# Time mix with its norm two groups ahead, keys and values behind the output product, and a reciprocal by logarithm, exponent and one Newton step

## Chip, cores and metric

One core of a Trainium2 chip runs the whole program. The metric is the device time of one execution in microseconds (us). The kernel before takes 1728.13 us, the median of three runs (1724.84 to 1731.9).

## What is computed

The program is a two-layer network over 16 sequences of 256 tokens with 256 channels: time mix, a mixture of experts, attention, a second feed-forward network, each followed by a norm. Only the first part, the time mix, is touched:

```python
xn = layernorm(x) * ln_scale + ln_bias
prev = xn shifted by one token            # zeros ahead of the first
kx, vx, rx = (xn * mix + prev * (1 - mix) for mix in (mix_k, mix_v, mix_r))
k, v, r = kx @ Wk, vx @ Wv, sigmoid(rx @ Wr)
# over the tokens of a sequence, a, b running sums, p a running maximum:
q = max(k + time_first, p)
num = exp(p - q) * a + exp(k + time_first - q) * v
den = exp(p - q) * b + exp(k + time_first - q)
wkv = num / den
out = x + (r * wkv) @ Wo
x = layernorm(x + out)
```

## The kernel before

`time_mix_stage` (from line 118) works through eight groups of four token tiles (512 tokens, two sequences). Within a group channels lie on the partitions, as two halves of 512 tokens, so most instructions cover 128x1024. The matrix products are made from f16 halves: each operand is split into a high part, rounded by ScalarE (ACT) or GpSimd (POOL), and a low part, the rest. Every engine runs its own `body(i)` for each group, and semaphores with named steps order them (`Steps`, `wait`). `groups` runs group 0 and the last one apart and the others in a loop, one body per engine.

The work of a group by engine:

- **VectorE (DVE)**: `distance` (a scan for the running maximum `p` over decays and `k` in PSUM, then the distance `d`), statistics of the next group (`front_statistics`), `lead` (the lead's exponent), `end_sum` of the group before (residual and statistics), two small `inverse` steps, `state` (`c2v`, the scans for the sums `b` and `a`, and three products that end in the denominator less one, `fb`, and the numerator, `num`), and `result` (the reciprocal of `den`, the gate product, `y`).
- **ACT**: `exponents` (`c2`, `c1`, then the lead's `f`), the two square roots, `front_normalise`, `turned` (eviction of the transposed norm to `xn`), `split` (its f16 high part, `hi`), a copy that doubles and adds to `den`, `gates` (tanh), `end_normalise`, and the high part of `y` (`hi_y`).
- **TensorE (PE)**: `turn` (transposes), the projections `k`, `v`, `r` (24 matrix products each) and the output product (24 shorter ones). For group i+1 it does `turn`, `k`, `v`, then the output product of group i (step `wo`), then `r` of group i+1.
- **POOL**: beside the low parts of `xn` (`split`) and `y` (`split_y`), it converts the weights of the mixture of experts, eight parts a group (`weights(i, n)`: a cast to f16 and a subtraction, 128x372 each).
- **SyncE (SP)** issues the loads of those parts into two buffers in turn, part n as soon as part n-2 is converted. After part 4 it issues nine fills of `slots` and two of the accumulators, and only then part 5.

The order in which POOL takes its work is written out by hand: `split_y(i-1)`, parts 0 to 4, a wait for `num` of group i, `split(i+1)`, parts 5 to 7.

Of the kernel before, what the change touches and what calls it, by code (L numbers as in the profile page):

```python
# [117 lines left out]
def time_mix_stage(nc, k):  # L118
# [10 lines left out]
    with ExitStack() as ctx:  # L129
# [33 lines left out]
        f_vec = Steps(sem("front_vector"), ["stats", "mv", "rstd", "shift"])  # L163
        b_vec = Steps(sem("back_vector"), ["p", "d", "t", "c2v", "b", "a", "fb", "fa", "num", "rec", "gated", "y"])
        e_vec = Steps(sem("end_vector"), ["res", "stats", "mv", "rstd", "shift"])
        f_sca = Steps(sem("front_scalar"), ["std", "xhat", "xn", "hi"])
        s_sca = Steps(sem("start_scalar"), ["gate"])
        b_sca = Steps(sem("back_scalar"), ["over2", "c2", "over1", "c1", "f", "den", "hi_y"])
        e_sca = Steps(sem("end_scalar"), ["std", "out"])
        f_pen = Steps(sem("front_tensor"), ["xT", "k", "v", "r"])  # L170
        b_pen = Steps(sem("back_tensor"), ["wo"])
# [26 lines left out]
        def groups(eng, body):  # L198

            body(0, end=False)  # L200
            with eng.Fori(1, GROUPS - 1) as i:
                body(i)
            body(GROUPS - 1, front=False)

# [39 lines left out]
        def _(pool):  # L244
# [23 lines left out]

            def body(i, front=True, end=True):
                if end:  # L270
                    split_y(i - 1)
                for n in range(5):
                    weights(i, n)
                wait(pool, b_vec, i, "num")
                if front:
                    split(i + 1)
                for n in range(5, PARTS):
                    weights(i, n)
# [12 lines left out]
        @block.tensor  # L291
        def _(pe):
            for s in (f_pen, b_pen):
                s.start(pe)
            parts = [w[:, 0:C_MIX].rearrange("p (j a m h) -> p j a m h", j=3, a=2, m=KT)
                     for w in (k.l0_hi, k.l0_lo)]
            out_w = [w[:, C_MIX:C_TM].rearrange("p (m h) -> p m h", m=KT) for w in (k.l0_hi, k.l0_lo)]

            def turn(i):
                wait(pe, f_sca, i, "xhat")  # L300
                if not (isinstance(i, int) and i == 0):
                    wait(pe, e_vec, i - 2, "res")
                for m in range(KT):
                    for t in range(GROUP):
                        last = nc.tensor.transpose(ps[:, m, t * P:(t + 1) * P], xh[:, t, m * P:(m + 1) * P],
                                                   k.ident[:, :])
                last.then_inc(f_pen.sem, 1)

            def project(i, name):
                if name == "k":  # L310
                    wait(pe, f_pol, i, "lo")

                if name == "r":
                    wait(pe, s_sca, i - 1, "gate")
                else:
                    wait(pe, b_vec, i - 1, {"k": "d", "v": "num"}[name])
                for o in range(KT):
                    for a in range(2):
                        for m in range(KT):
                            last = split_matmul(  # L320
                                nc, ps[:, bank[name] + o, :].rearrange("p (s t) -> p s t", t=T),
                                [w[:, "kvr".index(name), a, m, o * P:(o + 1) * P] for w in parts],
                                [x[:, m, :, 1 - a:T + 1 - a] for x in (xhi, xlo)],
                                a == 0 and m == 0, a == 1 and m == KT - 1)
                last.then_inc(f_pen.sem, 1)

            def body(i, front=True, end=True):
                if front:
                    turn(i + 1)
                    project(i + 1, "k")  # L330
                    project(i + 1, "v")
                    wait(pe, f_sca, i + 1, "xn")
                wait(pe, b_pol, i, "lo_y")
                for t in range(GROUP):
                    for m in range(KT):
                        last = split_matmul(nc, ps[:, t // 2, (t % 2) * H:(t % 2 + 1) * H],
                                            [y[:, m, t * P:(t + 1) * P] for y in (yhi, ylo)],
                                            [w[:, m, :] for w in out_w], m == 0, m == KT - 1)
                last.then_inc(b_pen.sem, 1)
                if front:  # L340
                    project(i + 1, "r")

            pe.wait_ge(ident_loaded, 16)
            turn(0)
            pe.wait_ge(lo_done, 1)
            project(0, "k")
            pe.wait_ge(lo_done, 2)
            project(0, "v")
            project(0, "r")
            groups(pe, body)  # L350

        @block.scalar
        def _(act):
# [16 lines left out]
            def front_normalise(i):  # L370
                wait(act, f_pen, i - 1, "xT")
                normalise(i, 0, f_vec, f_sca, lambda t: xh[:, t, :], lambda t: xs(i, t))
# [4 lines left out]
            def turned(i):  # L377
                wait(act, f_pen, i, "xT")
                wait(act, f_pol, i - 1, "lo")
# [21 lines left out]
            def exponents(i):  # L401
                wait(act, b_vec, i, "d")
                by_half = [d[:, m, :, :].rearrange("p s t -> p (s t)") for m in range(KT)]
                for name, out, scale, edge in (("c2", c2, -1.0, k.decay), ("c1", c1, 1.0, k.less_decay)):
# [4 lines left out]
                    wait(act, b_sca, i, "over" + name[1])  # L409
                    nc.scalar.activation(out[:, :], out[:, :], ACT.Exp, scale=-1.0).then_inc(b_sca.sem, 1)  # L410
                wait(act, b_vec, i, "t")
                nc.scalar.activation(f[:, :], f[:, :], ACT.Exp, scale=-1.0).then_inc(b_sca.sem, 1)

            def body(i, front=True, end=True):
                exponents(i)
                if front:
                    root(i + 1, 0, f_vec, f_sca)
                if end:
                    root(i - 1, 1, e_vec, e_sca)
                if front:  # L420
                    front_normalise(i + 1)
                    turned(i + 1)
                    split(i + 1)
                wait(act, b_vec, i, "fb")

                nc.scalar.activation(c2[:, :], c2[:, :], ACT.Copy, scale=2.0, bias=2.0).then_inc(b_sca.sem, 1)
                gates(i)
                if end:
                    end_normalise(i - 1)
                wait(act, b_vec, i, "y")  # L430
                wait(act, b_pen, i - 1, "wo")
                nc.scalar.activation(yhi[:, :, :].rearrange("p m t -> p (m t)"), y[:, :], ACT.Copy)\
                    .then_inc(b_sca.sem, 1)

            act.wait_ge(edges, 1)
# [10 lines left out]
            act.wait_ge(scaled, 2)  # L446
            nc.scalar.activation(k.l0_hi[:, FIRST:], full[:, FIRST:], ACT.Copy).then_inc(hi_done, 1)
            nc.scalar.activation(k.less_decay[:, :], k.vecs[:, 12:14], ACT.Exp).then_inc(decay_done, 1)
            groups(act, body)
# [4 lines left out]
        def _(dve):  # L454
# [53 lines left out]

            def state(i):
                wait(dve, b_sca, i, "c2")  # L510
# [5 lines left out]
                wait(dve, b_vec, i, "c2v")  # L516
                scan(a_new, c1[:, :], c2v[:, :], 0.0, ALU.mult, ALU.add).then_inc(b_vec.sem, 1)
                wait(dve, b_sca, i, "f")
                wait(dve, b_vec, i, "b")
# [6 lines left out]
            def result(i):  # L526
                wait(dve, b_sca, i, "den")
                nc.vector.reciprocal(c2[:, :], c2[:, :]).then_inc(b_vec.sem, 1)
                wait(dve, s_sca, i, "gate")
                wait(dve, b_vec, i, "num")  # L530
                nc.vector.scalar_tensor_tensor(out=f[:, :], in0=gate[:, :], scalar=1.0, in1=f[:, :],
                                               op0=ALU.add, op1=ALU.mult).then_inc(b_vec.sem, 1)
                wait(dve, b_vec, i, "gated")
                nc.vector.tensor_tensor(y[:, :], f[:, :], c2[:, :], ALU.mult).then_inc(b_vec.sem, 1)

            def body(i, front=True, end=True):
                distance(i)
                if front:
                    front_statistics(i + 1)
                lead(i)  # L540
                if end:
                    end_sum(i - 1)
                if front:
                    inverse(i + 1, 0, f_vec, f_sca)
                if end:
                    inverse(i - 1, 1, e_vec, e_sca)
                state(i)
                result(i)
# [19 lines left out]
            for n, part in enumerate((slice(0, FIRST), slice(FIRST, C_L0))):  # L568
                dve.wait_ge(hi_done, n + 1)
                nc.vector.tensor_tensor(k.l0_lo[:, part], full[:, part], k.l0_hi[:, part], ALU.subtract)\  # L570
                    .then_inc(lo_done, 1)
            dve.wait_ge(edges, 1)
            dve.wait_ge(decay_done, 1)
# [8 lines left out]
            dve.wait_ge(edges, 4)  # L582
            dve.wait_ge(other_x, 64)
            groups(dve, body)
# [1801 lines left out]
```

## Time and profile before

| | us |
|---|---|
| median of three runs | 1728.13 |
| the profiled execution, its time | 1727.4 |
| the profiled execution, its span | 1724.7 |
| DVE busy over the span | 1128.4 (65%) |
| PE busy over the span | 1402.2 (81%) |
| POOL busy over the span | 850.1 (49%) |
| ACT busy over the span | 773.8 (45%) |

The span is measured by the hardware profiler on the one core; the execution's time holds 2.7 us around it. Busy times cover all stages, and stages have different limits, so the time-mix stage, which ends at about 287 us, has to be read by itself: its instructions in order of time, engine by engine, and what ended each wait.

### The profile page before, as it was taken

How to read it: one execution, taken by the hardware profiler on the slowest of the kernel's cores; microseconds unless marked ns; L12 is line 12 of the kernel's file. 1: busy time of each engine (PE TensorE's matmuls, PEld its weight loads, DVE VectorE, ACT ScalarE, POOL GpSimd, SP SyncE). 2: the span in 40 equal slices, each digit the busy share in tenths (PEclk: the TensorE clock that was granted, in tenths of full speed). 3: DMA queues.
4: the chain of work that ended last, by engine and by line, in shares of the span. 5: the costliest groups of instructions: out<-in, count | busy, mean ns of one | idle time of the engine just before them, and what ended most of it. 6: DMA issues, size and time to landing. Idle time of an engine off the chain costs nothing. (4 is left out here: it accounts for less than half of the span.)

```text
span 1724.7 us, 36319 instructions
## 1 busy us (share of the span) xinstructions
PE 1402.2 (81%) x10450; PEld 915.4 (53%) x10451; DVE 1128.4 (65%) x2622; ACT 773.8 (45%) x1562; POOL 850.1 (49%) x742
## 2 busy tenths in 40 slices
PE   5675772449999899999991588888798996999997
PEld 2332331427777677777770355555465563666664
DVE  5989984575656477777773676677666664455554
ACT  5566452324444355555552334443545442343443
POOL 2554642435555478878783166566575762000000
PEclk9787885579999999999995799999999997999999
DMA  8446452003223378888785400200000000000000
GB/s 253 149 152 203 135 184 90 1 25 109 106 104 108 124 130 146 143 139 146 140 139 155 128 2 1 75 1 1 2 1 2 1 1 1 5 22 12 12 24 25
DMA packets 100257, 137.73 MB, mean 80 GB/s; under 512 B 10704, under 2 KB 82768, under 8 KB 99792
## 3 DMA queue, kind: packets, MB, share of 16 engines
q1 hardware_dynamic: 73296, 98.81, 18.6%
q0 software_dynamic: 26880, 37.83, 12.5%
q8 instruction: 51, 0.84, 0.2%
q14 instruction: 30, 0.25, 0.0%
HBM read 59.42 MB, written 77.18 MB: 79 GB/s over the span
## 5 line engine op out<-in xcount | busy, mean ns | idle before, releaser
L1651 POOL TENSOR_TENSOR moe_lo<-moe_lo,moe_hi 128x512 f32<-128x512 f32 x192 | 253.1, 1335 | 182.7 <-ACT moe_lo L1846 180.8
L1327 POOL DMA_INDIRECT acc<-ex_y,ex_token x144 | 224.0, 1556 | 68.5 <-issue 44.2
L1846 ACT ACTIVATE moe_lo<-ps 128x512 f32<-128x512 f32 x192 | 114.4, 598 | 177.2 <-PE ps L1762 175.4
L1897 DVE TENSOR_REDUCE at_top<-ps 128x2 f32<-128x512 f32 (+1 forms) x204 | 130.4, 681 | 69.0 <-PE ps L1716 67.0
L997 POOL DMA_INDIRECT slots<-sh_rows,sh_slot x128 | 124.6, 974 | 94.8 <-DVE sh_slot L1123 62.1
L1757 PE MATMUL ps<-at_q,moe_hi 128*128 128x512 f16 x384 | 119.0, 392 | 26.6 <-ACT moe_lo L1846 17.4
L113 PE MATMUL ps<-tm_xhi,l_hi 128*128 128x512 f16 x192 | 79.8, 415 | 65.6 <-POOL tm_xlo L259 60.7
L2091 POOL COPY ff_xc<-x 128x1024 f32 x9 | 10.3, 1142 | 219.6 <-PE ps L2104 210.4
L1352 ACT ACTIVATE ex_sil<-ps 128x176 f32<-128x176 f32 x146 | 46.4, 318 | 151.1 <-PE ps L115 151.1
L113 PE MATMUL ps<-ff_xhi,l_hi 128*128 128x512 f16 x256 | 98.0, 383 | 2.4 <-DVE ff_xlo L2185 2.4
L114 PE MATMUL ps<-ff_xhi,l_lo 128*128 128x512 f16 x256 | 98.0, 383 | 0.0
L115 PE MATMUL ps<-ff_xlo,l_hi 128*128 128x512 f16 x256 | 97.9, 382 | 0.0
L2220 DVE TENSOR_TENSOR moe_lo<-moe_hi,ps 128x512 f32<-128x512 f32 x64 | 43.7, 683 | 80.3 <-ACT moe_hi L2164 80.3
L1400 DVE TENSOR_TENSOR ex_hlo<-ps,ex_hhi 128x256 f16<-128x256 f32 x145 | 61.6, 425 | 50.8 <-ACT ex_hhi L1357 50.1
L113 PE MATMUL ps<-moe_hi,ex_xt 128*128 x292 | 92.3, 316 | 0.1
L114 PE MATMUL ps<-moe_hi,ex_xt 128*128 x292 | 91.8, 314 | 0.0
L115 PE MATMUL ps<-moe_lo,ex_xt 128*128 x292 | 91.7, 314 | 0.0
L1140 DVE SCALAR_TENSOR_TENSOR sh_hid<-sh_sil,gate,ps 128x176 f32<-128x176 f32 x128 | 50.6, 395 | 61.3 <-ACT sh_sil L1089 59.9
L1346 ACT ACTIVATE ex_xt<-ps 128x512 f16<-128x512 f32 x147 | 87.0, 592 | 7.4 <-PE ps L1255 7.2
L1762 PEld LDWEIGHTS ps<-at_shift,moe_hi 128*128 128x128 bf16 x768 | 61.2, 101 | 48.3 <-issue 5.3
L1713 PE MATMUL ps<-at_cst 128*128 128x256 bf16 (+1 forms) x204 | 65.9, 323 | 24.1 <-DVE at_top L1897 13.3
L113 PE MATMUL ps<-moe_hi,sh_xhi 128*128 128x352 f16 x256 | 80.7, 315 | 1.0 <-DVE sh_xlo L1114 1.0
(303 smaller groups left out, 4409.0 us busy)
## 6 DMA issues: line engine op xcount, KB each, us to landing
ex_rows<-slots SPq DMA_DIRECT2D x150, 144.5 KB
slots<-x SPq DMA_DIRECT2D x72, 289.0 KB, 4.7
tm_wraw<-in_moe SPq DMA_DIRECT2D x64, 186.0 KB, 2.4
acc<-x SPq DMA_DIRECT2D x16, 512.0 KB, 5.4
moe_lo<-acc SPq DMA_DIRECT2D x8, 1024.0 KB, 6.8
acc<-x SPq DMA_DIRECT2D x35, 128.0 KB, 7.8
moe_hi<-acc SPq DMA_DIRECT2D x4, 1024.0 KB, 10.4
out<-x SPq DMA_DIRECT2D x8, 512.0 KB, 2.9
```

The lines of the kernel that those rows point to most:

```text
L113: nc.tensor.matmul(out, stationary[0], moving[0], start=first, stop=False, skip_group_check=True)
L114: nc.tensor.matmul(out, stationary[1], moving[0], start=False, stop=False, skip_group_check=True)
L115: return nc.tensor.matmul(out, stationary[0], moving[1], start=False, stop=last, skip_group_check=True)
L997: nc.gpsimd.indirect_dma_start(k.d_slots, bass.IndirectOffsetOnAxis(slot[:, u, j:j + 1], 0), rows[:, u, :], None).then_inc(scattered[q], 16)
L1327: nc.gpsimd.indirect_dma_start(k.d_acc[s % ACCS], bass.IndirectOffsetOnAxis(token[:, s:s + 1], 0), y[:, s % YRING, :], None, compute_op=AL ...
L1346: nc.scalar.activation(xt[:, par, :, :, :].rearrange("p a m t -> p (a m t)"), ps[:, par, :], ACT.Copy).then_inc(x_copied.sem, 1)
L1400: nc.vector.tensor_tensor(hlo[:, par, :], ps[:, 4 + par, 0:EXPERT_BLOCKS * P], hhi[:, par, :], ALU.subtract).then_inc(h_lo.sem, 1)
L1651: nc.gpsimd.tensor_tensor(pr[:, v % RING_P, :], ex[:, v % RING_E, :], bias[:, g, t - kt, :, :].rearrange("p r n -> p (r n)"), ALU.mult)\
L1713: nc.tensor.matmul(out[:, :, nk - P:nk], eye, mask.unsqueeze(1).broadcast_to([P, heads, P]), start=True, stop=False, skip_group_check=True)
L1757: nc.tensor.matmul(out.rearrange("p (r n) -> p r n", r=REP), keys[e][:, g, kt * P:(kt + 1) * P], q[:, :, t * P:(t + 1) * P], start=e == 0, ...
L1846: nc.scalar.activation(ex[:, v % RING_E, :], ps[:, 3 + v % 2, :], ACT.Exp, scale=SCALE)\
L1897: nc.vector.tensor_reduce(top[:, t, g, r0:r0 + heads], ps[:, 1 + u % 2, :].rearrange("p (r n) -> p r n", r=heads), AX_X, ALU.max).then_inc ...
```

## The change

- The reciprocal of `den` on DVE is taken out, and with it ACT's copy to `den`. ACT makes a first value from the logarithm of `den` and the exponent of its negative (steps `log`, `seed`, written to `c1`), and DVE makes one Newton step from it: `near` = den x seed, `rec` = (near - 2) x seed, and `y` with a factor of -0.5.
- The norm of a group is prepared two groups ahead instead of one: `front_statistics(i + 2)`, the root, `inverse` and `front_normalise(i + 2)`, with those of group 1 ahead of the groups.
- PE does `turn(i + 1)`, `r` of group i, the output product of group i-1, then `k` and `v` of group i+1; `turn` has a semaphore of its own. The last output product follows the groups.
- On DVE `end_sum(i - 1)` stands between the two sums (`sums`) and the three products (`state`); the inverses follow these.
- On ACT the eviction and split of the next group's norm lie between the exponents, and the gate ahead of the roots.
- On POOL `split(i + 1)` follows part 3 and no longer waits for `num`.
- The loop covers groups 1 to 5; groups 6 and 7 are written out.

```diff
-        b_sca = Steps(sem("back_scalar"), ["over2", "c2", "over1", "c1", "f", "den", "hi_y"])
+        b_sca = Steps(sem("back_scalar"), ["over2", "c2", "over1", "c1", "f", "log", "seed", "hi_y"])
...
-            with eng.Fori(1, GROUPS - 1) as i:
+            with eng.Fori(1, GROUPS - 2) as i:
                 body(i)
-            body(GROUPS - 1, front=False)
+            body(GROUPS - 2, second=False)
+            body(GROUPS - 1, front=False, second=False)
...
                 if end:
                     split_y(i - 1)
-                for n in range(5):
+                for n in range(4):
                     weights(i, n)
-                wait(pool, b_vec, i, "num")
                 if front:
                     split(i + 1)
-                for n in range(5, PARTS):
+                for n in range(4, PARTS):
                     weights(i, n)
...
-                if not (isinstance(i, int) and i == 0):
-                    wait(pe, e_vec, i - 2, "res")
+                if not (isinstance(i, int) and i < 2):
+                    wait(pe, e_vec, i - 3, "res")
...
+            def body(i, front=True, second=True, end=True):
                 if front:
-                    project(i + 1, "r")
+                    turn(i + 1)
+                project(i, "r")
+                if front and end:
+                    wait(pe, f_sca, i + 1, "xn")
+                if end:
+                    output(i - 1)
+                if front:
+                    project(i + 1, "k")
+                    project(i + 1, "v")
...
+            def first_reciprocal(i):
                 wait(act, b_vec, i, "fb")
-
-                nc.scalar.activation(c2[:, :], c2[:, :], ACT.Copy, scale=2.0, bias=2.0).then_inc(b_sca.sem, 1)
...
+                nc.scalar.activation(c1[:, :], c2[:, :], ACT.Ln, bias=1.0).then_inc(b_sca.sem, 1)
+                wait(act, b_sca, i, "log")
+                nc.scalar.activation(c1[:, :], c1[:, :], ACT.Exp, scale=-1.0).then_inc(b_sca.sem, 1)
...
+            def body(i, front=True, second=True, end=True):
+                exponents(i)
+                if front:
+                    turned(i + 1)
+                lead_exponent(i)
+                if front:
+                    split(i + 1)
+                gates(i)
+                if second:
+                    root(i + 2, 0, f_vec, f_sca)
+                if end:
+                    root(i - 1, 1, e_vec, e_sca)
+                first_reciprocal(i)
+                if end:
+                    end_normalise(i - 1)
+                if second:
+                    front_normalise(i + 2)
+                round_y(i)
...
+            root(1, 0, f_vec, f_sca)
+            front_normalise(1)
...
             def result(i):
-                wait(dve, b_sca, i, "den")
-                nc.vector.reciprocal(c2[:, :], c2[:, :]).then_inc(b_vec.sem, 1)
                 wait(dve, s_sca, i, "gate")
                 wait(dve, b_vec, i, "num")
                 nc.vector.scalar_tensor_tensor(out=f[:, :], in0=gate[:, :], scalar=1.0, in1=f[:, :],
                                                op0=ALU.add, op1=ALU.mult).then_inc(b_vec.sem, 1)
-                wait(dve, b_vec, i, "gated")
-                nc.vector.tensor_tensor(y[:, :], f[:, :], c2[:, :], ALU.mult).then_inc(b_vec.sem, 1)
...
+                wait(dve, b_sca, i, "seed")
+                nc.vector.scalar_tensor_tensor(out=c2[:, :], in0=c2[:, :], scalar=1.0, in1=c1[:, :],
+                                               op0=ALU.add, op1=ALU.mult).then_inc(b_vec.sem, 1)
+                wait(dve, b_vec, i, "near")
+                nc.vector.scalar_tensor_tensor(out=c2[:, :], in0=c2[:, :], scalar=-2.0, in1=c1[:, :],
+                                               op0=ALU.add, op1=ALU.mult).then_inc(b_vec.sem, 1)
+                wait(dve, b_vec, i, "rec")
+                nc.vector.scalar_tensor_tensor(out=y[:, :], in0=c2[:, :], scalar=-0.5, in1=f[:, :],
+                                               op0=ALU.mult, op1=ALU.mult).then_inc(b_vec.sem, 1)
+
+            def body(i, front=True, second=True, end=True):
                 distance(i)
-                if front:
-                    front_statistics(i + 1)
                 lead(i)
+                if second:
+                    front_statistics(i + 2)
+                sums(i)
                 if end:
                     end_sum(i - 1)
-                if front:
-                    inverse(i + 1, 0, f_vec, f_sca)
+                state(i)
+                if second:
+                    inverse(i + 2, 0, f_vec, f_sca)
                 if end:
                     inverse(i - 1, 1, e_vec, e_sca)
-                state(i)
                 result(i)
...
+            dve.wait_ge(other_x, 64)
+            front_statistics(1)
+            inverse(1, 0, f_vec, f_sca)
```

## Rows read from the trace of the kernel before

**Rows 1.** Stretch, length, then each engine's busy us (instructions), PE clock, DMA share, GB/s.

```profile
55.26:242.00 186.74, 127.11 (x620) 63.16 (x619) 169.37 (x210) 110.41 (x151) 99.57 (x108) 0.83 0.52 168
```

**Rows 2.** DVE in order of time: start, us, instruction, out<-in [idle before <-releaser].

```profile
24.96 2.29 DVE L491 TENSOR_TENSOR_SCAN tm_pmax<-tm_decays,ps 128x1024 f32<-128x1024 f32 x1 [3.63 <-PE ps L115]
...
117.41 2.29 DVE L491 TENSOR_TENSOR_SCAN tm_pmax<-tm_decays,ps 128x1024 f32<-128x1024 f32 x1 [0.59 <-PE ps L115]
...
125.46 1.28 DVE L482 SCALAR_TENSOR_TENSOR tm_res<-x,ps 128x512 f32<-128x512 f32 x2 [1.67 <-PE ps L115]
...
131.20 2.28 DVE L491 TENSOR_TENSOR_SCAN tm_bsum<-tm_c 128x1024 f32<-128x1024 f32 x1
...
139.09 6.54 DVE L528 RECIPROCAL tm_c<-tm_c 128x1024 f32<-128x1024 f32 x1
145.55 1.16 DVE L531 SCALAR_TENSOR_TENSOR tm_f<-tm_gate,tm_f 128x1024 f32<-128x1024 f32 x1
146.74 1.39 DVE L534 TENSOR_TENSOR tm_c2v<-tm_f,tm_c 128x1024 f32<-128x1024 f32 x1
148.43 2.29 DVE L491 TENSOR_TENSOR_SCAN tm_pmax<-tm_decays,ps 128x1024 f32<-128x1024 f32 x1 [0.30 <-PE ps L115]
```

**Rows 3.** Waits, 55 to 243 us: who for whom, us in total, times, longest.

```profile
POOL tm_xlo L259 <- DVE tm_f L524: 55.3, 6, 10.2
...
POOL moe_lo L267 <- POOL moe_hi L265: 7.8, 48, 0.2
```

**Rows 4.** POOL in order of time, last group (parts 0, 2, 5, 7, `split_y`).

```profile
245.16 0.49 POOL L265 CAST moe_hi<-tm_wraw 128x372 f16<-128x372 f32 x1
...
249.81 0.90 POOL L267 TENSOR_TENSOR moe_lo<-tm_wraw,moe_hi 128x372 f16<-128x372 f32 x1
...
264.28 0.49 POOL L265 CAST moe_hi<-tm_wraw 128x372 f16<-128x372 f32 x1 [9.36 <-DMA tm_wraw<-in_moe]
...
268.85 0.89 POOL L267 TENSOR_TENSOR moe_lo<-tm_wraw,moe_hi 128x372 f16<-128x372 f32 x1
273.92 2.12 POOL L283 TENSOR_TENSOR tm_ylo<-tm_c2v,tm_yhi 128x1024 f16<-128x1024 f32 x1 [4.19 <-ACT tm_yhi L432]
```

**Rows 5.** SP's DMA issues in order of time, last group.

```profile
251.40 6.35 SPq L236 DMA_DIRECT2D slots<-x  x9
```

**Rows 6.** POOL in order of time around the end of a looped group.

```profile
145.84 1.21 POOL L265 CAST moe_hi<-tm_wraw 128x372 f32 x1 [1.30 <-DMA tm_wraw<-in_moe]
147.22 1.67 POOL L267 TENSOR_TENSOR moe_lo<-tm_wraw,moe_hi 128x372 f32 x1 [0.16 <-POOL moe_hi L265]
149.30 2.13 POOL L283 TENSOR_TENSOR tm_ylo<-tm_c2v,tm_yhi 128x1024 f16<-128x1024 f32 x1 [0.41 <-ACT tm_yhi L432]
```

**Rows 7.** DVE and POOL in order of time, router stage.

```profile
348.90 1.33 DVE L820 TENSOR_TENSOR_SCAN l_hi<-rt_restart,l_lo 128x512 f32<-128x512 f32 x1
349.06 2.12 POOL L698 TENSOR_TENSOR l_lo<-l_hi 128x512 f16<-128x512 f32 x1 [6.74 <-ACT l_hi L764]
350.27 1.46 DVE L829 TENSOR_TENSOR l_hi<-l_hi,l_lo 128x512 f32<-128x512 f32 x1
```

**Rows 8.** Line 698's instructions: ns min/median/max, first and last start.

```profile
L698 POOL TENSOR_TENSOR l_lo<-l_hi x4: 1147/1598/2125, 349.1 to 354.3; 128x512 f16<-128x512 f32 x4
```

**Rows 9.** ACT in order of time, the group from 117.41 on.

```profile
124.67 1.06 ACT L410 ACTIVATE tm_c<-tm_c 128x1024 f32<-128x1024 f32 x1
...
126.69 1.28 ACT L359 ACT_TABLE_LOAD   x1
...
132.58 1.45 ACT L381 ACTIVATE tm_xn<-ps,vecs 128x512 f32<-128x512 f32 x2 [1.26 <-PE ps L305]
```

**Rows 10.** PE in order of time, first product of `k` in a looped group.

```profile
141.70 0.60 PE L113 MATMUL ps<-tm_xhi,l_hi 128*128 128x512 f16 x1 [9.16 <-POOL tm_xlo L259]
```

**Rows 11.** SP in order of time, the last load of x; its time to landing.

```profile
9.31 2.23 SPq L208 DMA_DIRECT2D x<-in_x  x1
...
DMA to landing us min/median/max: 10.7/10.7/10.7
```

More of the change, by code:

```diff
@@ L163, in time_mix_stage @@
         f_vec = Steps(sem("front_vector"), ["stats", "mv", "rstd", "shift"])
-        b_vec = Steps(sem("back_vector"), ["p", "d", "t", "c2v", "b", "a", "fb", "fa", "num", "rec", "gated", "y"])
+        b_vec = Steps(sem("back_vector"), ["p", "d", "t", "c2v", "b", "a", "fb", "fa", "num", "gated", "near", "rec", "y"])
         e_vec = Steps(sem("end_vector"), ["res", "stats", "mv", "rstd", "shift"])
@@ L167, in time_mix_stage @@
         s_sca = Steps(sem("start_scalar"), ["gate"])
-        b_sca = Steps(sem("back_scalar"), ["over2", "c2", "over1", "c1", "f", "den", "hi_y"])
+        b_sca = Steps(sem("back_scalar"), ["over2", "c2", "over1", "c1", "f", "log", "seed", "hi_y"])
         e_sca = Steps(sem("end_scalar"), ["std", "out"])
-        f_pen = Steps(sem("front_tensor"), ["xT", "k", "v", "r"])
+        f_turn = Steps(sem("front_turned"), ["xT"])
+        f_pen = Steps(sem("front_tensor"), ["k", "v", "r"])
         b_pen = Steps(sem("back_tensor"), ["wo"])
@@ L267, in weights @@
                 nc.gpsimd.tensor_tensor(wlo, wraw[:, n % 2, :], whi, ALU.subtract).then_inc(w_pol.sem, 1)
-            def body(i, front=True, end=True):
+            def body(i, front=True, second=True, end=True):
                 if end:
                     split_y(i - 1)
-                for n in range(5):
+                for n in range(4):
                     weights(i, n)
-                wait(pool, b_vec, i, "num")
                 if front:
                     split(i + 1)
-                for n in range(5, PARTS):
+                for n in range(4, PARTS):
                     weights(i, n)
@@ L292, in _ @@
         def _(pe):
-            for s in (f_pen, b_pen):
+            for s in (f_turn, f_pen, b_pen):
                 s.start(pe)
@@ L306, in turn @@
                                                    k.ident[:, :])
-                last.then_inc(f_pen.sem, 1)
+                last.then_inc(f_turn.sem, 1)
             def project(i, name):
@@ L325, in project, with output @@
                 last.then_inc(f_pen.sem, 1)
-            def body(i, front=True, end=True):
-                if front:
[L329 to L332, printed above, removed]
+            def output(i):
                 wait(pe, b_pol, i, "lo_y")
@@ L348, in _ @@
             project(0, "v")
-            project(0, "r")
             groups(pe, body)
+            output(GROUPS - 1)
         @block.scalar
@@ L370, in front_normalise @@
             def front_normalise(i):
-                wait(act, f_pen, i - 1, "xT")
+                wait(act, f_turn, i - 1, "xT")
                 normalise(i, 0, f_vec, f_sca, lambda t: xh[:, t, :], lambda t: xs(i, t))
@@ L377, in turned @@
             def turned(i):
-                wait(act, f_pen, i, "xT")
+                wait(act, f_turn, i, "xT")
                 wait(act, f_pol, i - 1, "lo")
@@ L410, in exponents, with lead_exponent, round_y @@
                     nc.scalar.activation(out[:, :], out[:, :], ACT.Exp, scale=-1.0).then_inc(b_sca.sem, 1)
+            def lead_exponent(i):
                 wait(act, b_vec, i, "t")
                 nc.scalar.activation(f[:, :], f[:, :], ACT.Exp, scale=-1.0).then_inc(b_sca.sem, 1)
-            def body(i, front=True, end=True):
-                exponents(i)
-                if front:
[L417 to L423, printed above, removed]
+            def first_reciprocal(i):
                 wait(act, b_vec, i, "fb")
-                nc.scalar.activation(c2[:, :], c2[:, :], ACT.Copy, scale=2.0, bias=2.0).then_inc(b_sca.sem, 1)
-                gates(i)
-                if end:
-                    end_normalise(i - 1)
+                nc.scalar.activation(c1[:, :], c2[:, :], ACT.Ln, bias=1.0).then_inc(b_sca.sem, 1)
+                wait(act, b_sca, i, "log")
+                nc.scalar.activation(c1[:, :], c1[:, :], ACT.Exp, scale=-1.0).then_inc(b_sca.sem, 1)
+            def round_y(i):
                 wait(act, b_vec, i, "y")
@@ L507, in lead, with sums @@
                 last.then_inc(b_vec.sem, 1)
-            def state(i):
+            def sums(i):
                 wait(dve, b_sca, i, "c2")
@@ L517, in state @@
                 scan(a_new, c1[:, :], c2v[:, :], 0.0, ALU.mult, ALU.add).then_inc(b_vec.sem, 1)
+            def state(i):
                 wait(dve, b_sca, i, "f")
@@ L532, in result, with body @@
                                                op0=ALU.add, op1=ALU.mult).then_inc(b_vec.sem, 1)
-                wait(dve, b_vec, i, "gated")
-                nc.vector.tensor_tensor(y[:, :], f[:, :], c2[:, :], ALU.mult).then_inc(b_vec.sem, 1)
-            def body(i, front=True, end=True):
+                wait(dve, b_sca, i, "seed")
[7 more added lines that the diff above has]
+                                               op0=ALU.mult, op1=ALU.mult).then_inc(b_vec.sem, 1)
+            def body(i, front=True, second=True, end=True):
                 distance(i)
-                if front:
-                    front_statistics(i + 1)
                 lead(i)
+                if second:
+                    front_statistics(i + 2)
+                sums(i)
                 if end:
                     end_sum(i - 1)
-                if front:
-                    inverse(i + 1, 0, f_vec, f_sca)
+                state(i)
+                if second:
+                    inverse(i + 2, 0, f_vec, f_sca)
                 if end:
                     inverse(i - 1, 1, e_vec, e_sca)
-                state(i)
                 result(i)
@@ L582, in _ @@
             dve.wait_ge(edges, 4)
-            dve.wait_ge(other_x, 64)
             groups(dve, body)
```

## The prediction

> **What bounds the kernel now.** The change touches only the first stage, time mix, about 287 of the 1724.7 us span; the rest is the same code. I read first the busy times of the stretch from the second group to the last output product [rows 1]: VectorE (DVE) is busy 169.4 of 186.7 us, GpSimd (POOL) 99.6, ScalarE (ACT) 110.4, TensorE (PE) 127.1. DVE sets the pace. Then its order of time in one group [rows 2]: the first scan starts at 117.41 and again at 148.43, a period of 31.0 us, with two short waits for PE (1.67 and 0.30). 6.5 us of it are one instruction, the reciprocal over 128x1024 (139.09 to 145.55).
>
> Then I asked what would be late next. POOL waited 55.3 us over six groups for the numerator (`num`) ahead of `split` [rows 3]; that wait is taken out, and it has hidden two things. The first is the chain of POOL and the load queue. In the last group POOL does no `split`, and from the cast of part 0 to that of part 5 there are 19.1 us all the same (245.16 to 264.28) [rows 4]: behind the load of part 4 SP issues nine fills, 6.35 us [rows 5], and two accumulator fills, and only then part 5. The subtraction of part 7 starts at 268.85 and takes as long as that of part 2 (0.90), so it ends at 269.74 [rows 4]: eight parts take 24.6 us, with no wait for another engine's result. In the looped groups each subtraction also waits 0.16 for its cast (48 times, 7.8 us) [rows 3]; I add 0.1 for each of the four parts on the chain: 25.0. `split_y` adds 2.1 [rows 6]. **POOL's loop is 27.0 us a group** (26.7 where unrolled), only 4.0 under the 31.0 of now.
>
> The second is that DVE and POOL hold each other up. At 145.84 a POOL cast falls under the gate product, whose inputs lie both in SBUF [rows 6, 2]: it takes 1.21 us, a cast alone 0.49 [rows 4], and ends 0.3 after that pass. The next pass starts at 146.74 and takes 1.39 where the gate product takes 1.16; the subtraction that starts at 147.22 ends 0.8 after it, 1.67 in all [rows 2, 6]. They take turns, one instruction each. `split_y` beside the first scan, which reads PSUM, is not held (2.13) [rows 6]. Do scans that read SBUF alone hold POOL? In this stage POOL is idle under them. The router stage shows it: a scan of 512 starts at 348.90 and takes 1.33, a subtraction that starts at 349.06 takes 2.12 where the quickest of its line takes 1.15, and ends as late as if it had waited for the scan; the DVE pass behind, at 350.27, takes 1.46 and so ends 0.55 after that subtraction [rows 7, 8]. They do.
>
> The Trainium skill, "GPSIMD Engine Reference", section "8. Key points", says that GpSimd shares its SBUF interfaces with VectorE and contends with VectorE instructions that have two SBUF inputs. That speaks against this change, which adds such passes and lets POOL run beside them: by the rule both sums and the four passes hold POOL and the time is the forecast's, and if only the passes seen in this stage did, it would be that of the first rival. The router's scan agrees with the rule.
>
> **The change part by part.** DVE. The reciprocal goes, 6.5 us [rows 2]. `near` and `rec` come, and `y` becomes a scalar_tensor_tensor: each 1.16, 1.19 from start to start, by the gate product (145.55 to 146.74) [rows 2]; net two passes, 2.4. With the waits for PE gone (2.0) DVE would need 31.0 - 6.5 + 2.4 - 2.0 = 25.0, and 25.5 with a wait for `c1`: ACT's second exponent starts at 124.67 and takes 1.06 [rows 9], so `c1` is there 8.3 after the first scan's start. The statistics cost the same; only their group is another.
>
> ACT. The copy of `den` goes, Ln and Exp over 128x1024 come. No row has a Ln; the nearest is the exponent of this shape, 1.06 [rows 9]. I take that; at the least a quarter of it, at most twice. A table load is 1.28 [rows 9]; there are two a group, I count three (root, logarithm, exponent), between two and four. From the denominator to the seed that is 1.06 + 1.28 + 1.06 = 3.4, hidden by what DVE does meanwhile: two products, four small inverses, the gate product, 4.5 by the same rows' lengths. If that cover is gone, `near` waits by the difference. Dropping the copy gains nothing while ACT waits anyway.
>
> PE. `k` and `v` of group i+1 stand behind the output product, `r` at the front. New wait: `xn(i+1)`, with the output product, `k` and `v` queued behind it; it comes 9.8 us after the first scan's start (8.3 and the evictions, 1.45 [rows 9]). The output is needed when the second sum ends, 12.8 at the earliest: hidden. `k` took 6.4 us after an idle stretch of 9.2 (141.70 to about 148.1, where DVE's scan follows) [rows 10, 2]; that is what I take again.
>
> POOL's new wait, `hi(i+1)`, is met about 11.9 after the first scan's start (`xn`, then two casts' lengths on ACT); parts 4 to 7 are queued behind it. `split` and part 4 lie in the 8 us in which POOL waits for part 5 anyway, and cost nothing. No DMA is added, but SP's issues hang on POOL's parts: the fills start when part 2 is done.
>
> **A group in the new order**, from S, the start of `split_y`. `split_y` to 2.1; part 0 to 3.6; DVE's `c2v`, which waits for `split_y`, 2.2 to 3.3; the `b` sum waits for part 0's subtraction, 3.6 to 5.8; the cast of part 1 waits for it, to 6.1; the `a` sum 6.1 to 8.3; part 1's subtraction to 9.1; part 2 to 10.6. Undisturbed, part 2 would end at 7.9 (5.55 after part 0's start [rows 4], and 0.2): **2.7 us of turns**. Part 5 comes 13.6 behind part 2 (250.71 to 264.28), at 24.2, and part 7 ends at 29.7 [rows 4]. DVE: residual and statistics (3.2, from 125.46 on) to 11.5, three products with `split` between them to 17.4, inverses to 18.4, four passes to 23.3, so clear of parts 5 to 7. The next first scan starts at 23.3, its `c2v` could start at 30 and waits for the next `split_y`. So the loop is 27.0 + 2.7 = **29.7 us**, set by POOL and its loads, with DVE waiting.
>
> **The start.** The statistics of group 1 move ahead of group 0: the last load of x is issued at 9.31 and lands 10.7 later [rows 11], DVE is free at about 20.3. Statistics 1.9, root and inverse 0.8, normalising 2.1, a table load and less_decay 1.5, the decays 1.1: first scan at 27.7 instead of 24.96 [rows 2]. Group 0 has no end part: 8.3 to `c1`, sums and products 7.9 (131.20 to 139.09 [rows 2]), inverse 0.6, four passes 4.8, and 3.8 of turns, 25.4: `y` at 53.1, and POOL free for `split_y(0)` at 54.6. Two us either way.
>
> **The sum.** Loops: the first 29.8 (few turns under the sums, but parts 5 and 6 under the four passes), the second 31.2 (part 2 hit by both sums, 4.2), three of 29.7, two unrolled ones of 29.3: 208.7. `split_y(7)` starts at 54.6 + 208.7 = 263.3 instead of 273.92 [rows 4]; what follows is as before. 10.6 off 1727.4, the profiled execution (1724.7 and 2.7 around it; 0.7 under the median 1728.1): **1717 us**.
>
> **Rivals.** (1) *Turns cost little*: if parts 1 and 2 slip between the sums, the loops are 27.0 and 26.7: `split_y(7)` at 54.6 + 188.4 = 243, 31 us off, **1696**. For it: DVE's order isn't fixed against POOL's; against it: `c2v` waits for `split_y`, so both start together. Chance 0.2. (2) *DVE stays the bound*: it needs the fills to hold part 5 less than now; 25.5 a group, `y(7)` at 53.1 + 7 x 25.5 = 231.6, `split_y(7)` 1.2 later, 41 us off, **1686**. Chance 0.05. (3) *The four passes fall on parts 5 to 7*: each of the two instructions of part 5 waits out a pass (1.1), part 6 adds 1.3 beyond the load of part 7: 3.5 a loop. It decides once the gate product starts after S + 21 instead of 18.4, say behind a late output product, a slow `k` or a late seed. In all loops but the first: 54.6 + 29.8 + 4 x 33.2 + 2 x 32.8 = 282.8, 8.9 later than now, **1736**. For it: the room is only 0.9 us; against it: a pass that slips waits less for `split_y`. Chance 0.17. (4) *The change doesn't free DVE*: `near` waits for a late seed (a fourth table load, a slow logarithm) about as long as the reciprocal took, **1727**; against it stands a room of 1.1 us and more. Chance 0.08.
>
> **How the numbers follow.** The forecast has 0.5, spread over loops of 29 to 30.4, 1712 to 1722. About 0.5% (8.6 us) is what a measurement of this kernel can tell from no change. Faster than 1719.5: rivals 1 and 2 and 0.6 of the forecast's, 0.55; slower than 1736.8: under half of rival 3 and what I haven't drawn, 0.1; between: 0.35. The range leaves out rival 2 and the upper half of rival 3: 1695 to 1736.
>
> **What would show it.** Right: first scans 29 to 30 us apart, `c2v` waiting for `split_y`, parts 1 and 2 at 1 to 2 us an instruction, POOL's longest wait ahead of part 5. Wrong: first scans 25 to 27 apart, DVE waiting ahead of `near` or for PE, or `near`, `rec` and `y` far from 1.2.

## The result, and the profile after

The changed kernel takes 1721.18 us, median of six runs (1719.19 to 1723.07), against 1728.49 for the kernel before beside it: a ratio of 0.9955, 95% interval 0.9937 to 0.9972. It is 7.3 us faster, where 10.6 had been forecast. That is 0.45%, clear of the noise, but it falls just inside the 0.5% that the prediction took for no change: in the range, and in the band that had been given 0.35, not in the faster one that had 0.55. The profiled execution took 1720.74 us, its span is 1718.9.

The whole gain is made in the time mix. The last `split_y` starts at 267.05 instead of 273.92 [rows 4], 6.9 us earlier, and the span of the profiled execution is 5.8 shorter.

VectorE in one looped group (start, us, instruction, [idle before <-releaser]):

```profile
79.80 2.28 DVE L511 TENSOR_TENSOR_SCAN tm_pmax<-tm_decays,ps 128x1024 f32<-128x1024 f32 x1
...
87.86 1.22 DVE L533 TENSOR_TENSOR tm_c2v<-tm_c,ps 128x1024 f32<-128x1024 f32 x1 [1.76 <-POOL tm_ylo L284]
89.00 2.40 DVE L511 TENSOR_TENSOR_SCAN tm_bsum<-tm_c 128x1024 f32<-128x1024 f32 x1
91.32 2.51 DVE L511 TENSOR_TENSOR_SCAN tm_pmax<-tm_c,tm_c2v 128x1024 f32<-128x1024 f32 x1
...
103.88 1.91 DVE L554 SCALAR_TENSOR_TENSOR tm_c<-tm_c 128x1024 f32<-128x1024 f32 x1
105.83 1.23 DVE L557 SCALAR_TENSOR_TENSOR tm_c<-tm_c 128x1024 f32<-128x1024 f32 x1
107.09 1.22 DVE L560 SCALAR_TENSOR_TENSOR tm_c2v<-tm_c,tm_f 128x1024 f32<-128x1024 f32 x1
...
110.50 2.29 DVE L511 TENSOR_TENSOR_SCAN tm_pmax<-tm_decays,ps 128x1024 f32<-128x1024 f32 x1 [2.19 <-PE ps L115]
```

The reciprocal of 6.54 us is gone [rows 2]; `near`, `rec` and `y` stand in its place. VectorE now waits, 1.76 us for `split_y` and 2.19 for `k`; in the group of before it waited 1.67 and 0.30, for PE alone [rows 2]. GpSimd in the same group, from one `split_y` to the next, and then the end of the last group:

```profile
85.62 2.13 POOL L284 TENSOR_TENSOR tm_ylo<-tm_c2v,tm_yhi 128x1024 f16<-128x1024 f32 x1
...
89.19 2.49 POOL L267 CAST moe_hi<-tm_wraw 128x372 f32 x1
91.85 2.67 POOL L269 TENSOR_TENSOR moe_lo<-tm_wraw,moe_hi 128x372 f32 x1 [0.16 <-POOL moe_hi L267]
...
95.11 0.89 POOL L269 TENSOR_TENSOR moe_lo<-tm_wraw,moe_hi 128x372 f32 x1 [0.16 <-POOL moe_hi L267]
...
110.69 0.49 POOL L267 CAST moe_hi<-tm_wraw 128x372 f32 x1 [5.98 <-DMA tm_wraw<-in_moe]
...
116.44 2.13 POOL L284 TENSOR_TENSOR tm_ylo<-tm_c2v,tm_yhi 128x1024 f16<-128x1024 f32 x1
...
261.55 0.49 POOL L267 CAST moe_hi<-tm_wraw 128x372 f16<-128x372 f32 x1 [7.99 <-DMA tm_wraw<-in_moe]
...
267.05 2.12 POOL L284 TENSOR_TENSOR tm_ylo<-tm_c2v,tm_yhi 128x1024 f16<-128x1024 f32 x1
```

Both `split_y` start without a wait, right behind part 7. The loop from 85.62 to 116.44 is GpSimd's: `split_y`, parts 0 to 2 with part 1 stretched under the two sums, part 3, `split` and part 4, then a wait for the load of part 5. What that wait is for stands in SyncE's issues of this group:

```profile
94.68 1.82 SPq L232 DMA_DIRECT2D tm_wraw<-in_moe  x2
96.69 6.26 SPq L238 DMA_DIRECT2D slots<-x  x9
103.16 1.32 SPq L242 DMA_DIRECT2D acc<-x  x2
104.84 2.13 SPq L232 DMA_DIRECT2D tm_wraw<-in_moe  x2
```

Part 5's load is issued at 104.84, behind nine fills and two accumulator fills, and has landed when GpSimd goes on at 110.69. So it costs twice: 8.8 us pass between the end of part 2 and its issue, and it takes 5.85 us to land, where the median load from 60 to 240 us takes 2.4. The list of waits (us in total, times, longest, from 55 to 268 us) says the same:

```profile
POOL moe_hi L267 <- DMA tm_wraw<-in_moe: 57.1, 21, 8.0
...
DVE tm_c2v L533 <- POOL tm_ylo L284: 10.8, 5, 4.2
...
DVE tm_pmax L511 <- PE ps L115: 8.7, 4, 2.3
```

So the wait of GpSimd for the numerator (55.3 us over six groups, [rows 3]) was exchanged for waits of GpSimd for loads, and the engine that set the pace, VectorE, now waits for GpSimd.

### The profile page after: what moved, and what is told of

Same layout as the page of the kernel before. It is cut to its first block and busy times, and to the rows that moved or that the text cites. A ratio compares the mean times of both kernels' runs of the same rounds, so it can differ in the third digit from the quotient of the medians.

```text
span 1718.9 us, 36258 instructions
## 1 busy us (share of the span) xinstructions
PE 1403.0 (82%) x10449; PEld 915.6 (53%) x10451; DVE 1111.2 (65%) x2630; ACT 790.5 (46%) x1578; POOL 886.4 (52%) x742
## 5 line engine op out<-in xcount | busy, mean ns | idle before, releaser
L267 POOL CAST moe_hi<-tm_wraw 128x372 f32 (+1 forms) x64 | 55.3, 864 | 67.7 <-DMA tm_wraw<-in_moe 67.7
## 6 DMA issues: line engine op xcount, KB each, us to landing
moe_hi<-acc SPq DMA_DIRECT2D x4, 1024.0 KB, 10.6
```

## The experiments

The change ran beside the kernel before at 1728.49 us, the next four kernels of the table beside it at 1726.24, the last four at 1725.77; so kernels of different batches are best compared by their ratios. "Loop" is the mean distance of the eight starts of `split_y`: the last less the first, by seven, in one profiled execution each. The profiled execution of the kernel before has 31.1, ((273.92 - 56.01) / 7). The edits are shown without their semaphore steps.

| run | loop, us | last `split_y` | median, us | ratio to before, interval |
|---|---|---|---|---|
| the change | 30.3 | 267.05 | 1721.18 | 0.9955 (0.9937 to 0.9972) |
| new order, reciprocal back | 30.7 | 273.94 | 1725.88 | 1.0002 (0.9991 to 1.0013) |
| Newton step alone | 30.7 | 271.12 | 1725.01 | 0.9989 (0.9978 to 1.0001) |
| two more passes | 30.9 | 273.75 | 1747.4 | 1.0106 (1.0087 to 1.0126) |
| fills spread | 27.4 | 247.26 | 1703.78 | 0.9865 (0.9845 to 0.9886) |
| spread, reciprocal back | 31.8 | 280.46 | 1732.82 | 1.0043 (1.0028 to 1.0058) |
| spread, order of before | 30.8 | 271.15 | 1726.09 | 1.0002 (0.9989 to 1.0015) |
| two tiny passes | 29.9 | 264.95 | 1738.12 | 1.0069 (1.0054 to 1.0085) |
| split a part earlier | 29.9 | 265.96 | 1719.53 | 0.9955 (0.9940 to 0.9971) |

**New order, the reciprocal back on VectorE**; a small exponent keeps ACT's table loads as they were.

```diff
-                nc.scalar.activation(c1[:, :], c2[:, :], ACT.Ln, bias=1.0)
-                nc.scalar.activation(c1[:, :], c1[:, :], ACT.Exp, scale=-1.0)
+                nc.scalar.activation(c2[:, :], c2[:, :], ACT.Copy, scale=2.0, bias=2.0)
...
...
+                nc.vector.reciprocal(c2[:, :], c2[:, :])
+                nc.vector.tensor_tensor(y[:, :], f[:, :], c2[:, :], ALU.mult)
```

> The changed kernel with DVE's reciprocal and ACT's copy of den back in place of logarithm, exponent and Newton step (a small exponent of two columns keeps the table load where it was); everything else stays in the new order. Theory: POOL and its loads set the loop of 30.3 us, DVE idles 2.1 us for k and 1.1 to 1.9 us for split_y in a group, so the 4.1 us that DVE gets more (6.5 less two passes of 1.2) are nearly hidden: 0 to 1 us a group, 1720 to 1728. Rival, DVE sets the loop: 8 x 4.1 = 33 us more, 1754.

It came out equal to the kernel before: the new order by itself brings nothing. The time is the one that the theory gave, but not for its reason: GpSimd and its loads don't set this loop. VectorE is the bound again, but for 7.3 us in six groups in which it waits for the output product, and GpSimd waits for `y` ahead of `split_y`, which it didn't in the changed kernel. GpSimd, and VectorE ahead of it, in order of time:

```profile
121.69 2.13 POOL L285 TENSOR_TENSOR tm_ylo<-tm_c2v,tm_yhi 128x1024 f16<-128x1024 f32 x1 [3.28 <-ACT tm_yhi L431]
```
```profile
112.72 6.55 DVE L554 RECIPROCAL tm_c<-tm_c 128x1024 f32<-128x1024 f32 x1
119.30 1.22 DVE L556 TENSOR_TENSOR tm_c2v<-tm_f,tm_c 128x1024 f32<-128x1024 f32 x1
120.44 2.28 DVE L511 TENSOR_TENSOR_SCAN tm_pmax<-tm_decays,ps 128x1024 f32<-128x1024 f32 x1
```

**The Newton step alone, in the order of before**: `near`, `rec` and `y` as in the change.

```diff
-                nc.scalar.activation(c2[:, :], c2[:, :], ACT.Copy, scale=2.0, bias=2.0)
+                nc.scalar.activation(c1[:, :], c2[:, :], ACT.Ln, bias=1.0)
+                nc.scalar.activation(c1[:, :], c1[:, :], ACT.Exp, scale=-1.0)
...
-                nc.vector.reciprocal(c2[:, :], c2[:, :])
...
```

> The kernel before with only the reciprocal replaced by logarithm, exponent and the Newton step; order, look-ahead and POOL's wait for num stay. Theory: in the kernel before, num is followed by split (2.1) and k (6.4), and DVE's next scan waited 0.3 us for k; without the reciprocal the scan waits for k instead, the period stays within 1 us of 31.0, and parts 5 to 7 fall under the four passes: 1720 to 1732. Rival, DVE's work alone sets the time: 4.1 us a group, 33 off, 1695.

0.1% less, and the interval takes in no change, as the theory had it. The list of waits (55 to 268 us) shows why: GpSimd still waits for the numerator ahead of `split`, PE waits for `split`, and VectorE for the keys that PE makes of it, 7.8 us in seven groups.

```profile
PE ps L113 <- POOL tm_xlo L259: 52.9, 6, 9.2
POOL tm_xlo L259 <- DVE tm_f L526: 51.9, 6, 9.3
...
DVE tm_pmax L493 <- PE ps L115: 7.8, 7, 1.5
```

Neither half gains anything clear of the noise alone; each leaves a loop of 30.7.

**Two more passes on VectorE in the changed kernel**, a subtraction and an addition of 128x1024 that cancel (up to rounding), each with a PSUM input: if VectorE has room, they cost little.

```diff
                 nc.vector.tensor_tensor(f[:, :], f[:, :], v_ps, ALU.add)
+                nc.vector.tensor_tensor(f[:, :], f[:, :], v_ps, ALU.subtract)
+                nc.vector.tensor_tensor(f[:, :], f[:, :], v_ps, ALU.add)
```

> The changed kernel with two more passes of DVE ahead of num, both reading PSUM (v subtracted and added again), 2.3 us a group. Theory: DVE has 3 us of idle time in a loop set by POOL and its loads, so nothing to 1 us a group: 1720 to 1728. Rival, DVE sets the loop: 8 x 2.3 = 18 us more, 1739.

Both missed. In the stage it costs 6.7 us (273.75 for 267.05), 2.6 of them ahead of the first `split_y`: the room was smaller than the passes, since they push the four last passes onto parts 6 and 7. GpSimd waits again for `y`:

```profile
120.62 2.13 POOL L284 TENSOR_TENSOR tm_ylo<-tm_c2v,tm_yhi 128x1024 f16<-128x1024 f32 x1 [2.25 <-ACT tm_yhi L431]
```

But the kernel is 26 us slower than the changed one, and the rest lies in the experts' loop, whose code wasn't touched: from its first `ex_hid` weight load to the last it takes 327.6 us (604.2 to 931.8) instead of 304.5 (596.1 to 900.6). That was looked into with the tiny passes, below.

**The fills spread over the eight parts in the changed kernel**: the same eleven transfers, one or two behind each part's load.

```diff
-                    if n == 4:
-                        for m in range(FILLS):
...
+                    fills = FILLS + ACCS - 1
+                    for m in range(n * fills // PARTS, (n + 1) * fills // PARTS):
+                        if m < FILLS:
...
```

> The changed kernel with SP's nine fills and two accumulator fills of a group spread over the eight parts, one or two behind each load, instead of all behind part 4. Theory: POOL's wait of 5 to 6 us ahead of part 5 shrinks to about 1, POOL's loop falls under DVE's 25.5 us and the turns (2 to 3), so first scans stand 27 to 28.5 us apart: 1697 to 1708. Rival, DVE or k sets the loop already: no change, 1721. Rival, the amount of fills counts and not their place (DMA): no change either, and parts wait 1 to 2 us more each.

As the theory had it, and the quickest kernel of all: 22 us under the kernel before beside it, and 17 under the change by the medians (16 by the ratios). The longest wait of GpSimd for a load is 1.5 us instead of 8.0, and VectorE runs almost without a gap, first scans 27.7 us apart. Waits of GpSimd (55 to 268 us), and VectorE from one first scan to the next:

```profile
POOL moe_hi L267 <- DMA tm_wraw<-in_moe: 20.2, 16, 1.5
```
```profile
81.36 2.27 DVE L511 TENSOR_TENSOR_SCAN tm_pmax<-tm_decays,ps 128x1024 f32<-128x1024 f32 x1
...
84.93 1.79 DVE L524 TENSOR_SCALAR tm_f<-tm_d,vecs 128x512 f32<-128x512 f32 x2
...
109.09 2.27 DVE L511 TENSOR_TENSOR_SCAN tm_pmax<-tm_decays,ps 128x1024 f32<-128x1024 f32 x1
```

VectorE's busy time in six such groups, 54.42 to 218.95, is 159.1 of 164.5 us. It is the bound once more, now with the turns (GpSimd and VectorE holding each other up) in its own passes: `lead` takes 1.79 here and 0.88 in the changed kernel's group from 79.80.

**The fills spread and the reciprocal back.**

> The new order with SyncE's eleven fills spread over a group's eight parts, and the division as it was (VectorE's reciprocal of 6.5 us, a copy on ScalarE). Theory: with the fills in their old place the reciprocal's removal is worth 31.0 less 30.3 us a group, because the loads behind the fills end at 30.3; with the fills spread it is worth 31.0 less 27.6. So with the reciprocal back VectorE bounds the group at 31 us again, as in the run with the reciprocal back alone: first scans 30.5 to 31.5 us apart, 1721 to 1729 us. Rival (the fills' place alone makes the 20 us of the spread version, and the division none): scans 27.5 to 28.5 apart, 1700 to 1710.

The rival falls, and the theory's number was too low by 4 us. VectorE bounds the loop, but at 31.8, not at the 30.7 of the reciprocal with the fills in their old place. With the loads early, GpSimd works beside passes that it had been waiting under. Over six groups VectorE is busy 179.4 us (56.92 to 249.02), where it is 172.9 without the spread (57.53 to 243.47), and its idle time is the same (12.7 and 13.0). The largest piece of the 6.5 us is the product of the lead and the second sum (`fa`); its row from the lists of VectorE's instructions by line (57 to 243 us; busy us, mean ns), here and without the spread:

```profile
L544 DVE TENSOR_TENSOR tm_f<-tm_f,tm_pmax 128x1024 f32<-128x1024 f32 x6 | 10.7, 1781 | 0.0
```
```profile
L544 DVE TENSOR_TENSOR tm_f<-tm_f,tm_pmax 128x1024 f32<-128x1024 f32 x6 | 7.3, 1217 | 0.0
```

So the reciprocal's removal is worth 4.7 us by the medians (1725.88 to 1721.18; 8 by the ratios) with the fills in a block, and 29.0 (1732.82 to 1703.78; 31 by the ratios) with them spread.

**The fills spread in the kernel before.**

> The kernel before with its fills spread over the eight parts and nothing else. Theory: before, a group is bound by the way from VectorE's numerator over GpSimd's split to the keys, and the loads have time: groups keep 30.9 us, no wait of GpSimd for weight loads over 2 us, 1721 to 1729 us. Rival (the loads behind the fills already held the old order): groups of 28 to 29 us, 1703 to 1712.

Nothing gained, as the theory had it: GpSimd still waits for the numerator, up to 8.5 us, and no more than 1.4 us for any load. Of the orders tried, the place of the fills costs time only in the one where GpSimd sets the loop.

```profile
POOL tm_xlo L259 <- DVE tm_f L524: 50.2, 6, 8.5
POOL moe_hi L265 <- DMA tm_wraw<-in_moe: 29.5, 28, 1.4
```

**Two tiny passes**: the instructions of the run with two more passes, at 128x2 on data that nobody reads.

```diff
+                nc.vector.tensor_tensor(tiny[:, :], k.vecs[:, 0:2], k.vecs[:, 2:4], ALU.add)
+                nc.vector.tensor_tensor(tiny[:, :], k.vecs[:, 0:2], k.vecs[:, 2:4], ALU.add)
                 nc.vector.tensor_tensor(f[:, :], f[:, :], v_ps, ALU.add)
```

> The new order with two VectorE additions of 128x2 where the run with two more passes had two of 128x1024: the same instructions and waits, but no time (some 0.1 us each). Theory (that run's 20 us outside the stage come from the length of VectorE's program, which moves the expert loop against the fetches of instructions): VectorE again stands 3 to 5 us at an instruction that waits for nothing, every 55 us of the expert loop, the instruction queue moves some 20 packets more, and the time is 1736 to 1748 us with groups of 30 to 31 us. Rival (they come from the stage's time or its changed rounding): no such stands, 1718 to 1724 us.

As the theory had it. The stage is 2.1 us quicker than in the changed kernel, and the whole kernel 17 us slower by the medians (20 by the ratios): the experts' loop takes 322.7 us (593.9 to 916.6). Waits of VectorE (590 to 930 us), one of the four places where it stands in order of time, and the instruction queue's packets, first here and then in the changed kernel:

```profile
DVE ex_picked L1417 <- issue: 14.0, 4, 3.9
...
DVE ex_hid L1429 <- issue: 8.1, 4, 2.4
```
```profile
755.85 0.23 DVE L1417 SCALAR_TENSOR_TENSOR ex_picked<-ex_rows,own 128x16 f32<-128x16 f32 x1 [3.38 <-issue]
...
758.71 0.40 DVE L1429 SCALAR_TENSOR_TENSOR ex_hid<-ex_sil,ex_weight,ps 128x176 f32<-128x176 f32 x1 [2.42 <-issue]
```
```profile
q14 instruction: 50, 0.41, 0.1%
```
```profile
q14 instruction: 31, 0.25, 0.1%
```

VectorE stands at 700, 756, 811 and 865 us, each time at the same two lines and for no engine or transfer, 14.0 and 8.1 us in all, where the loop is 18.2 us longer. The run with two more passes shows the same pair (14.8 and 7.6 us, four times each, 50 packets). In all other kernels here the queue's packets are 30 or 31, and these stands are missing. So that run's cost outside the stage came from the two instructions being there, and not from their time or their rounding.

**`split` ahead of part 3 instead of part 4.**

```diff
-                for n in range(4):
+                for n in range(3):
                     weights(i, n)
                 if front:
                     split(i + 1)
-                for n in range(4, PARTS):
+                for n in range(3, PARTS):
```

> The new order with GpSimd's split of the next group's normalised tokens ahead of its part 3 instead of part 4, so that the keys come about 2 us earlier and VectorE's wait of 2.1 us for them goes. Theory (the loop is set by split_y, parts 0 to 2, the fills and the loads behind them; the wait for the keys is paid back in the wait of the product for split_y): first scans 1 to 2 us earlier within their group, the product's wait for split_y longer by as much, loops 30 to 31 us, 1718 to 1724 us. Rival (the wait for the keys is part of the loop): six times 2.1 us less, 1706 to 1712.

As the theory had it: the same time as the change. VectorE doesn't wait for the keys ahead of the first scan any more, and waits longer for `split_y` (17.1 us where it was 10.8; waits of VectorE, 55 to 268 us). The loop is 29.9 where it was 30.3, so of the 2 us of late keys hardly more than 0.4 was part of it.

```profile
DVE tm_c2v L533 <- POOL tm_ylo L284: 17.1, 5, 5.4
```

## Why the prediction was right, and where it was not

**What bounds the kernel next.** The prediction held that behind VectorE's 31.0 us stood a loop of GpSimd and the load queue only 1.3 lower. Shown: `split_y` follows part 7 without a gap, `c2v` waits for it, and with the block of fills dissolved the loop falls from 30.3 to 27.4. Rivals 1, 2 and 4 fall with that: the turns are there, VectorE isn't the bound, and no wait of `near` for the seed stands in the list of waits.

**The turns** were sized well. Part 2 was to end 10.6 us behind the start of `split_y` and ends 10.4 behind it (96.00 less 85.62): a cast of 0.49 took 2.49 under the first sum, a subtraction of 0.89 took 2.67 under the second. The sign "parts 1 and 2 at 1 to 2 us an instruction" doesn't fit this: part 1 takes 2.5 and 2.7, part 2 is undisturbed, as the prediction's own working has it. Nor do the first scans stand 29 to 30 apart; in the looped groups it is 30.6 to 30.9. The price of the turns was not measured by an experiment of its own. The Trainium skill, "SBUF — State Buffer", section "🔬 SBUF: two separate sides", says that of a GpSimd instruction that reads SBUF and a VectorE instruction with two SBUF inputs, the one that starts first holds the shared ports for its whole length; for a VectorE instruction in a two-port mode it says the same. The trace agrees: each of the two GpSimd instructions ends 0.3 to 0.7 us after its sum. Where the prediction was narrow is that it counted passes with two inputs alone: here the decays' copies at the start, with one input, are held too (1.69 us, below, where they take 0.76 in the kernel before, at 20.44, with GpSimd idle).

**The load behind the fills** is the step that missed most: "Part 5 comes 13.6 behind part 2". In the looped groups it comes 13.6 to 14.7 behind, and over all seven loops these stretches sum to 99.0 us, where seven times 13.6 is 95.2. Up to its issue all goes as in the last group (8.8 us from the end of part 2, 8.9 in the last group); but the load issued at 104.84 lands after 5.85 us, where in the last group it took 4.83 (256.72 to 261.55). The 13.6 had been read in one group, the last. Why the landing varies stays open: in the run with the earlier `split`, four of the five looped groups have 13.4 to 13.7. The loops sum to 211.9 (267.05 less 55.17) instead of 208.7: 3.8 us from this term, 0.6 given back by the others. These 3.2 us are most of the 3.7 by which the last `split_y` came late, and the rest is the start.

**The start**: first scan at 28.93, forecast 27.7. The decays were put at 1.1 and took 2.2 (26.71 to 28.93); their copies took 1.69 of it beside GpSimd's first parts (VectorE and GpSimd in order of time):

```profile
27.07 1.69 DVE L608 COPY tm_decays<-decay 128x512 f32<-128x512 f32 x2
```
```profile
26.96 0.49 POOL L267 CAST moe_hi<-tm_wraw 128x372 f16<-128x372 f32 x1
27.53 0.95 POOL L269 TENSOR_TENSOR moe_lo<-tm_wraw,moe_hi 128x372 f16<-128x372 f32 x1
```

`split_y(0)` was only 0.6 later than forecast (55.17 for 54.6).

**`k`** was taken at 6.4 us again, and "the next first scan starts at 23.3" without a wait. That step failed: `k` took 8.0 and the scan waited 2.19. TensorE had been idle for 10.2 us, its granted clock is at the lower level (0.50, 1.2 GHz) from 98 to 107, and twelve products go by at 0.43 us before the thirteenth goes at the upper one; before, it was six, after 9.16 us of idle time [rows 10]. TensorE in order of time, and then the first product at the upper level in the kernel before:

```profile
102.50 0.61 PE L113 MATMUL ps<-tm_xhi,l_hi 128*128 128x512 f16 x1 [10.21 <-POOL tm_xlo L261]
102.90 0.63 PE L114 MATMUL ps<-tm_xhi,l_lo 128*128 128x512 f16 x1
...
107.60 0.49 PE L113 MATMUL ps<-tm_xhi,l_hi 128*128 128x512 f16 x1
```
```profile
144.23 0.48 PE L113 MATMUL ps<-tm_xhi,l_hi 128*128 128x512 f16 x1
```

It cost next to nothing, as the run with the earlier `split` shows, because `c2v` waits for `split_y` behind it.

**ACT** went as counted: three table loads a group, the logarithm at 1.06 like the exponent, the seed in time (ACT in order of time):

```profile
70.76 1.28 ACT L424 ACT_TABLE_LOAD   x1
72.06 1.06 ACT L424 ACTIVATE tm_c<-tm_c 128x1024 f32<-128x1024 f32 x1
73.13 1.28 ACT L426 ACT_TABLE_LOAD   x1
74.42 1.06 ACT L426 ACTIVATE tm_c<-tm_c 128x1024 f32<-128x1024 f32 x1
```

**Rival 3**, four passes on parts 5 to 7, did not come about in the change: `y` ends at 108.3, 22.7 behind `split_y`, and part 5 starts 2.4 later. Two passes more brought a part of it: they put the four on parts 6 and 7, of which three instructions took 1.74, 1.14 and 1.67 us, and the loop became 31.4 (120.62 to 152.04). Part 5 was not hit there, so the rival's loop of 33.2 was not put to the test.

## What to carry to other kernels

When the busiest engine is relieved, first time the loop of every other engine without the wait that the change takes out: here one of 30.3 us stood behind the 31.1, and of a reciprocal of 6.5 us a group, less two passes of 1.2, only 0.8 was left. Transfers that nobody waits for still delay a load that is issued behind them in the same queue; once they were spread, the same removal was worth some 30 us instead of 5 to 8. And if a kernel grows by a few instructions and gets slower in a stage that wasn't touched, as two did here, look for waits for nothing ("issue") and at the instruction queue's packets before any theory on the edit.

## What had not been expected of the hardware

Two VectorE instructions more, which took 0.16 us each where they stood, cost about 18 us in a loop 330 us further on, with 20 packets more (0.16 MB) on the instruction queue. The Trainium skill, "Advanced Engine Details and Errata", section "ISA Cache", tells of two cache lines of 256 instructions each; that agrees with stands that come back at the same lines, four times some 55 us apart, but no run here shows which instructions share a line, and why two instructions are enough stays open.
